# Places 3 and 4 of the first layer's gathers: an empty place reads the zero row instead of being skipped

### What does this kernel compute?

```python
adj = bernoulli(0.000976562, (4096, 4096)).astype(float32)      # 64 MB
h = maximum(layernorm(x), 0)
node_att = softmax(h @ node_w, axis=0)
e = where(adj > 0, (h @ edge_w) @ (h @ edge_w).T, -9e15)
x = x + (adj * (node_att * softmax(e, axis=1))) @ (h @ weight) + bias
h = maximum(layernorm(x), 0)
A_ = adj + eye(4096); s = rsqrt(A_.sum(axis=1))
x = x + maximum((A_ * s[:, None] * s[None, :]) @ h @ W, 0)
```

### What does the change do?

The constant that says from which place on a gather has the bounds check goes from 3 to 5. Places 3 and 4 then have none, and an empty place fetches the zero row; the chunk (place 5) keeps its check.

```diff
-OFTEN = 3
+OFTEN = KD
```

### What does the profiler show before the change?

One profiled execution on the slowest core, in us unless ns is written; L12 is line 12 of the kernel. 1 busy time (PEld: TensorE's weight loads), 2 busy tenths in 40 slices (PEclk: granted clock), 3 DMA queues, 4 the chain that ended last, 5 costly groups with the idle time before them and its releaser, 6 DMA issues.

```text
span 513.0 us, 9816 instructions
## 1 busy us (share of the span) xinstructions
PE 417.9 (81%) x2616; PEld 341.5 (67%) x2616; DVE 417.1 (81%) x2167; ACT 300.4 (59%) x563; POOL 333.3 (65%) x336
## 2 busy tenths in 40 slices
PE   3159788998999998999997877963598889898885
PEld 2036566877798886988886766952276666676663
DVE  6968988899999997999996988677288779797731
ACT  8694868667777797779887952246033334333211
POOL 1006377577777775777774775777677777777770
PEclk9566998999999999999999989788589999999988
DMA  7999999788999998989998224335334444444441
GB/s 234 405 373 411 391 385 358 268 280 307 306 371 328 331 352 277 348 318 353 332 329 311 77 60 152 84 88 161 120 112 135 120 123 138 128 137 123 143 121 65
DMA packets 38462, 121.22 MB, mean 236 GB/s; under 512 B 7264, under 2 KB 25219, under 8 KB 34308
## 3 DMA queue, kind: packets, MB, share of 16 engines
q1 hardware_dynamic: 18644, 80.75, 41.8%
q0 software_dynamic: 15600, 35.61, 23.1%
q10 hardware_dynamic: 4160, 4.19, 2.5%
HBM read 114.95 MB, written 12.58 MB: 249 GB/s over the span
## 4 chain that ended last, share of the span: by engine, by line
DVE 28%; PE 23%; ACT 15%; issue 15%; DMA 13%; POOL 6%; ACTq 0%; POOLq 0%; SPq 0%; DVEq 0%
DMA HJ<-h_rows,A 8%; ACT junk L920 6%; POOL HJ L394 5%; PE z L1158 4%; DMA HJ<-h_rows,NBR 3%; PE lists L1239 3%; PE g_rows L1239 3%; DVE prod L535 3%; PE code L1100 3%; PE by_row L1090 2%; ACT G L968 2%; DVE st L418 2%; ACT DG L956 2%; PE o L1168 2%; ACT G L981 2%
## 5 line engine op out<-in xcount | busy, mean ns | idle before, releaser
L354 POOL DMA_INDIRECT HJ<-h_rows,NBR x192 | 193.9, 1010 | 118.8 <-issue 47.0
L394 POOL DMA_INDIRECT HJ<-h_rows,A x101 | 103.7, 1027 | 34.4 <-issue 24.7
L920 ACT ACTIVATE junk<-A 128x2048 bf16<-128x2048 f32 x64 | 121.8, 1904 | 1.0
L1158 PEld LDWEIGHTS z<-DG,HJ 128*128 128x128 f32 x768 | 94.4, 198 | 2.0
L1158 PE MATMUL z<-DG,HJ 128*128 128x128 f32 x768 | 94.1, 281 | 0.0
L1100 PE MATMUL code<-A,POW 128*128 128x256 bf16 x512 | 68.4, 288 | 0.0
L535 DVE CUSTOM_DVE_ANT_0 prod<-G,HJ 128x256 f32<-128x256 f32 x160 | 64.0, 418 | 0.8 <-DMA HJ<-h_rows,NBR 0.4
L1239 PE MATMUL g_rows<-HJ,A 128*128 128x256 f32 x160 | 47.6, 424 | 16.0 <-DMA HJ<-h_rows,A 15.4
L1100 PEld LDWEIGHTS code<-A,POW 128*128 128x128 bf16 x512 | 48.7, 100 | 14.1 <-issue 0.7
L1239 PE MATMUL lists<-HJ,A 128*128 128x256 f32 x160 | 43.7, 411 | 6.4 <-DMA HJ<-h_rows,A 6.4
L1239 PEld LDWEIGHTS g_rows<-HJ,A 128*128 128x128 f32 x160 | 28.2, 198 | 29.3 <-DMA HJ<-h_rows,A 21.3
(11 more groups left out here) (199 smaller groups left out, 894.3 us busy)
## 6 DMA issues: line engine op xcount, KB each, us to landing
A<-in_adj_dram SPq DMA_DIRECT2D x32, 2048.0 KB
X<-in_x_dram SPq DMA_DIRECT2D x4, 1024.0 KB, 11.7
h_rows<-G SPq DMA_DIRECT2D x4, 1024.0 KB, 8.9
out_dram<-junk SPq DMA_DIRECT2D x32, 128.0 KB, 1.7
HJ<-h_rows,NBR POOLq DMA_INDIRECT x204
HJ<-h_rows,A POOLq DMA_INDIRECT x101, 2.9
h_rows<-G ACTq DMA_DIRECT2D x1, 1408.0 KB, 12.1
h_rows<-G ACTq DMA_DIRECT2D x1, 1280.0 KB, 5.6
```

Of the source, the lines that this page charges most:

```text
L354: g.indirect_dma_start(out=HJ[:, t % SLOTS, c, :], out_offset=None, in_=table0, in_offset=bass.IndirectOffsetOnAxis(ap=NBR[:, t, c:c + 1], ...
L394: g.indirect_dma_start(out=HJF[:, DRING * (K2 - 1) + c % CRING, :], out_offset=None, in_=table1, in_offset=bass.IndirectOffsetOnAxis(ap=NB ...
L920: checked.by(S_.activation(junk[:], A[:, t % ABUF, j * (N // 2):(j + 1) * (N // 2)], ACT.Square, accum_out=SQ[:, t, j:j + 1]))
L1158: mm = MM(bZ[:, d * P:(d + 1) * P], HJ[:, t % SLOTS, c, d * P:(d + 1) * P], DG[:, t % 2, c, :], start=c == 0, stop=c == CH - 1)
```

### What were the times without the change?

| | before |
|---|---|
| median of 3 runs (lowest to highest), us | 510.7 (510.35 to 519.7) |
| the profiled execution's own time, us | 514.75 |
| its span in the trace, us | 513.0 |
| PE / DVE / ACT / POOL busy, us | 417.9 / 417.1 / 300.4 / 333.3 |
| first layer's gathers on POOL (L354), count, busy us, mean ns | 192, 193.9, 1010 |
| queue of the gathers (q0): packets, MB, share of 16 engines | 15600, 35.61, 23.1% |
| queue of the direct loads and stores (q1): packets, MB, share | 18644, 80.75, 41.8% |

### Faster or slower?

Slower: a run takes 0.78% more time than it did.

| | before | after |
|---|---|---|
| median (lowest to highest), us, 34 runs each | 511.21 (506.58 to 521.49) | 515.6 (509.55 to 526.25) |
| ratio of after to before | | 1.0078, 95% interval 1.0056 to 1.0100 |
| the profiled execution's own time / its span, us | 514.75 / 513.0 | 518.76 / 516.9 |

The change makes the kernel slower by 0.78%, about 4.0 us (0.0078 x 511.21; 2.9 to 5.1 us by the interval).

The account below looks back on a forecast made before the run. The prediction took VectorE to bound the first layer's loop, with the DMA engines full but inside its pace. It summed 510.7 + 2.2 (early window) + 0.6 (late gathers elsewhere) = 513.5 us, range 508.5 to 522.

Parts of the forecast that it names:

- What is added: Places 3 and 4, empty in 43% and 63% of rows: 136 more 1 KB rows per tile, 4.45 MB in all.
- What is removed: The check of 64 gathers: GpSimd's issue times move by some hundredths of a microsecond each; with its slack, no effect.
- What the bytes cost the DMA engines: First layer's loop, 100 to 200 us: 1.76 MB more is 5.5 points, lifting share 0.86 to about 0.92.
- the case in which everything is paid in full: DMA engines limit throughout, or zero-row reads hold each other up: 13.5 us, 524 us; slower by over 2%: chance 0.18.
- Where the loss arises: 2.2 us in the early window, 0.6 us for late gathers elsewhere; the rest hidden inside VectorE's pace.
- the first term: Early window, DMA share already 0.96: six tiles' 0.83 MB at 371 GB/s cannot hide, 2.2 us.
- the second: Gathers that come a little late outside the early window: 0.6 us added.
- waits once, 0.4 us: Over 210 us VectorE waits for gathered rows once, 0.4 us: gathers are close behind but do not bind.
- VectorE's pace: First layer's loop: VectorE sets the pace, busy 57.74 of 60 us (100 to 160) and 47.10 of 50 (220 to 270).
- The other side: Strongest way to a slower kernel: all 4.45 MB paid at about 330 GB/s, 524 us; slower by over 2%: chance 0.18.

### Why the prediction came out as it did

The time lay within the stated range: 513.5 us was forecast, 2.8 us above before, and the change cost 0.78%, about 4.0 us (2.9 to 5.1). The main cause of the loss is that the gather of the chunk (the edges beyond five to a row), the sixth and last one of a tile, lands too late. The 4.4 MB of zero rows lift the DMA share from 0.86 to 0.93 in the middle of the loop, that gather's landing moves from 8.7 and 9.1 us after its start to 9.1 to 10.7 us, and VectorE waits 3.9 us for it where it had waited 0.4. With the chunk's gather issued ahead of the five places, and every one of the extra bytes still read, VectorE waits for no row and the kernel takes 0.9979 (0.9940 to 1.0017) of the time before instead of 1.0078 (1.0056 to 1.0100). The same earlier issue without the extra bytes gave 1.0014 (0.9982 to 1.0047), so it is no gain by itself. Of the 4.0 us the pair of traces shows 2.4 in the loop, from tile 8 to tile 31; where the rest falls is not shown.

- *What is added.* The prediction had 4.45 MB by a Poisson estimate of the empty places. The gather queue went from 35.61 to 40.03 MB, 4.42 more. This step held.
- *What is removed.* It expected the unchecked gathers to be some hundredths of a microsecond shorter on GpSimd, with no effect. The 192 gathers took 190.2 us in place of 193.9, 58 ns for each of the 64 that lost the check, and GpSimd's waits for VectorE's indices grew from 19.8 to 24.4 us. This step held.
- *What the bytes cost the DMA engines.* It reckoned 5.5 points of share between 100 and 200 us at the old rate per MB. They took 7.0 (21.9% to 28.9%). The step sized the new rows like the others, while they all come from one row: with 128 zero rows in place of one, for all five places, nearly the same bytes took 25.9%. The one row was named in the prediction, but only as a part of the case in which everything is paid in full.
- *Where the loss arises.* This is the step that failed. The sum put 2.2 us into the window before 100 us, because the DMA share was 0.96 there, and 0.6 us into late gathers elsewhere. In the trace one wait of 0.39 us falls before 100 us (at 79.21). Tile 8 is reached 1.3 us sooner than before (122.56 against 123.86), but that goes with the clock: TensorE was granted 0.50 (1.2 GHz) from 85 to 90 us before and 1.00 after. Among the four kernels whose traces show such a fall, tile 8 comes 55.2 and 55.5 us behind tile 2 where empty places are skipped, and 55.0 and 55.1 where they are read. The other six waits, 3.6 us together, lie between 139 and 255 us, and from tile 8 to tile 31 the loop is 2.4 us longer. So the first term should have been near zero and the second four to six times as large (2.4 to 3.6 against 0.6). That the sum came near is luck: two errors of opposite sign.
- *Why it failed.* It read "waits once, 0.4 us" as slack. A wait list shows what came late and not how nearly the rest came late. The chain of waits of the kernel before had a gather that landed 8.68 us after its start, just when VectorE came, and in six tiles between tile 8 and tile 21 the score followed the start of the chunk's gather by only 8.6 to 8.8 us. One microsecond more of landing time was not hidden there, at a DMA share (0.93, with 0.92 forecast) that was reckoned to be inside VectorE's pace.
- *The other side.* That all 4.45 MB would be paid in full, 13.5 us, did not happen: the adjacency loads never made TensorE or ScalarE wait, and of those 13.5 us only 2.9 to 5.1 showed.

Not settled: how much of the loss is the count of bytes and how much the single row. With 128 zero rows in place of one the changed kernel measured 1.0009 in place of 1.0078; with the chunk's check gone too, the same step showed nothing (1.0101 in place of 1.0102, with wide intervals). Nor is the size of the loss settled: with the check kept on places 3 and 4 and nothing skipped the kernel measured 1.0033 (0.9994 to 1.0072), though it read the same bytes, VectorE waited no less (4.5 us) and the DMA share was the same (0.93 and 0.95 from 100 to 160 and from 160 to 220 us). The missing check is hardly the reason, as the kernel with the early chunk had no check on these places either and lost nothing.

### What carries over to other kernels?

When a change adds transfers, look for the transfer that is issued last before its consumer and measure the time from its issue to its use, tile by tile; an empty wait list does not say that there is slack. If that time is no longer than the landing takes on busy DMA engines, move this transfer forward in its queue before saving bytes: here about 4 to 5 us more between its issue and its use left no loss that could be measured from 4.4 MB more. What stands for "nothing" in a gather costs less time of the DMA engines when it is skipped, or spread over several rows, than when all of it is read from one; a gain in the kernel's time from the spreading is not shown.

### What did the runs show of the hardware?

- A gather of 128 edges with rows of 1 KB, beside loads of 2 MB and at a DMA share of 0.86 to 0.98, landed 8.7 to 10.7 us after GpSimd began it (the gathers that VectorE waited for in the kernels before and after); in the second layer of the kernel before, at a share of 0.43 from 360 to 500 us, the median of the same kind of gather was 2.9 us from issue to landing. The Trainium skill ("DMA: Bandwidth & Descriptors", section "Anatomy of one DMA — SWDGE (gpsimd) path") gives a fit of 2.0 us plus bytes / 436e3; for 128 KB that is 2.3 us, an estimate by that page, near the 2.9 us of the quiet stretch and far from what the busy one shows.
- Reading one row of HBM from many partitions took more time of the DMA engines than reading 128 rows: 3.37 against 3.04 points of share per MB, and with more such reads 3.54 against 2.93 (from 100 to 200 us). Two kernels that skip the same rows and differ only in the order of issue show 3.16 and 3.37, so the first of the two distances alone would be weak; the shares of the whole span, 26.8 to 27.3% in three kernels against 25.1%, bear it out.
- A bounds check costs GpSimd about 40 to 60 ns a gather: (193.9 - 190.2) us / 64 is 58 ns, and with the check kept and nothing skipped (192.7 - 190.2) us / 64 is 39 ns. Skipped rows save bytes but not packets: the gather queue shows 15600 packets with 35.61, 40.03 and 42.36 MB alike.
